# Cross attention and a routed FFN: TensorE's filler products in the attention loop are left out

### Which function is being tuned?

```python
def _L0_xattn_ref(input1, input2, ...):          # input1 = layernorm(x), 256x512 a batch
    theta_x = einsum('ld,bdt->btl', theta_w, input2) + theta_b
    phi_x = einsum('ld,bdt->blt', phi_w, input1) + phi_b[:, None]
    scores = einsum('btl,bls->bts', theta_x, phi_x)     # 512x512
    p = softmax(scores, axis=-1)
    g_x = einsum('ld,bdt->btl', g_w, input1) + g_b
    t_x = einsum('bts,bsl->blt', p, g_x)
    mu, var = mean and variance of t_x over (1, 2)
    h = relu((t_x - mu) * rsqrt(var + LN_EPS) * ln_gamma + ln_beta)
    return einsum('ol,blt->bot', out_w, h) + out_b + input2
x = x + _L0_xattn_ref(_layernorm(x), ctx_2048, ...)
# router: softmax of xt @ gate_w.T, the top 8 of 32 experts, weights normalised
# every expert: silu(xt @ w_gate) * (xt @ w_up), then @ w_down
x = x + _L0_ffn_ref(_layernorm(x), gate_w, w_gate, w_up, w_down)
```

### What does the change do?

The fillers are products of a zero matrix with zeros (bf16, 128x128 by 128x512) into bank 0 of PSUM; nobody reads their result. Their two calls with `FILL` are removed. This takes three products out of steps 1 to 7 and two out of steps 1 to 6, 33 in all. Those with `FILL_LAST`, in steps 7 and 8, stay (four and two products). No wait, no other instruction and no buffer changes.

```diff
-    FILL, FILL_LAST = (3, 2), (2, 4)
+    FILL_LAST = 2, 4
@@
                 if prev:
                     if not cur:
                         keep_clock(WARM)
-                    else:
-                        fill(FILL[0])
                     if is_last(b):
                         mean_of_means()
                         fill(FILL_LAST[1])
@@
                 if cur and nxt:
-                    if prev:
-                        fill(FILL[1])
                     mean_of_means()
```

### What does the profiler show before the change?

One profiled execution on the slowest core, in us unless ns is written; L12 is line 12 of the kernel. 1 busy time (PEld: TensorE's weight loads), 2 busy tenths in 40 slices (PEclk: granted clock), 3 DMA queues, 4 the chain that ended last, 5 costly groups with the idle time before them and its releaser, 6 DMA issues.

```text
span 758.7 us, 24265 instructions
## 1 busy us (share of the span) xinstructions
PE 708.8 (93%) x3682; PEld 584.4 (77%) x3683; DVE 566.7 (75%) x1355; ACT 434.8 (57%) x1047; POOL 380.1 (50%) x297
## 2 busy tenths in 40 slices
PE   7999999988788799999999999999999999999994
PEld 5466555656667688889988999889988889888993
DVE  4578888878655488677877878877887778767882
ACT  1775666662035366556666666666667566656662
POOL 2006777767776434443544544434553455444554
PEclk9999999999799999999999999999999999999997
DMA  8996777587898999999999999999999999999995
GB/s 297 361 335 234 261 269 288 215 289 273 291 299 188 184 211 224 218 202 237 215 225 240 225 211 238 224 251 228 244 236 245 211 229 248 243 210 227 220 155 79
DMA packets 174405, 179.85 MB, mean 237 GB/s; under 512 B 36864, under 2 KB 128768, under 8 KB 174368
## 3 DMA queue, kind: packets, MB, share of 16 engines
q0 software_dynamic: 30976, 73.48, 43.0%
q1 hardware_dynamic: 118240, 67.67, 35.1%
q10 hardware_dynamic: 25152, 38.30, 15.6%
HBM read 92.25 MB, written 87.13 MB: 236 GB/s over the span
## 4 chain that ended last, share of the span: by engine, by line
SPq 38%; PE 23%; issue 18%; DMA 7%; POOL 7%; ACT 4%; DVE 2%; ACTq 1%; DVEq 1%; POOLq 0%
SPq L320 23%; SPq L325 8%; POOL x_sorted L512 6%; SPq L439 5%; PE bank L1532 3%; PE bank L1533 3%; PE bank L1539 3%; DMA x_sorted<-xn_kept,slots 3%; DMA x_all<-x_sorted 2%; PE bank L1325 2%; DMA x_sorted<-prob,last_slots 1%; PE bank L1504 1%; ACT prob L670 1%; PE bank L1505 1%; PE bank L1506 1%
## 5 line engine op out<-in xcount | busy, mean ns | idle before, releaser
L569 POOL DMA_INDIRECT out_dram<-ctx_all,x_all x144 | 243.2, 1689 | 276.7 <-issue 131.5
L1532 PE MATMUL bank<-gu_hi,xT_hi 128*128 x576 | 194.7, 338 | 2.1 <-ACT xT_hi L800 1.2
L1533 PE MATMUL bank<-gu_lo,xT_hi 128*128 x576 | 195.6, 340 | 0.0
L813 ACT ACTIVATE ctx_all<-bank 128x512 f32<-128x512 f32 x144 | 86.0, 597 | 104.9 <-issue 78.9
L512 POOL DMA_INDIRECT x_sorted<-xn_kept,slots x96 | 100.0, 1042 | 86.7 <-issue 82.0
L1539 PE MATMUL bank<-gu_hi,xT_lo 128*128 x576 | 137.9, 361 | 0.0
L1208 DVE STREAM_TRANSPOSE x_all<-x_all 128x512 f32<-128x512 f32 x146 | 103.9, 712 | 26.5 <-DMA x_all<-x_sorted 22.2
L1255 DVE SCALAR_TENSOR_TENSOR probT<-probT,x_all,bank 128x192 f32<-128x192 f32 x144 | 59.5, 413 | 79.3 <-ACT probT L821 70.5
L1532 PEld LDWEIGHTS bank<-gu_hi,xT_hi 128*128 128x128 f32 x576 | 108.5, 188 | 10.7 <-issue 5.0
L1533 PEld LDWEIGHTS bank<-gu_lo,xT_hi 128*128 128x128 f32 x576 | 108.4, 188 | 5.6
L800 ACT ACTIVATE xT_hi<-x_all 128x512 fp32r<-128x512 f32 x146 | 91.7, 628 | 34.7 <-DVE x_all L1208 34.6
(11 more groups left out here) (222 smaller groups left out, 1109.7 us busy)
## 6 DMA issues: line engine op xcount, KB each, us to landing
x_all<-x_sorted SPq DMA_DIRECT2D x578, 64.0 KB
gu_raw<-in_w_gate_up_dram ACTq DMA_DIRECT2D x28, 768.0 KB
down_raw<-in_w_down_dram ACTq DMA_DIRECT2D x28, 512.0 KB
x_sorted<-pad_rows SPq DMA_DIRECT2D x1, 8720.0 KB, 31.3
x_all<-in_x_dram SPq DMA_DIRECT2D x8, 512.0 KB, 4.9
ctx_all<-in_ctx_dram SPq DMA_DIRECT2D x8, 512.0 KB, 6.6
out_dram<-x_all SPq DMA_DIRECT2D x8, 512.0 KB, 5.9
gu_raw<-in_w_gate_up_dram SPq DMA_DIRECT2D x4, 768.0 KB
```

What stands on the lines that cost most here:

```text
L569: pool.indirect_dma_start(out=out, out_offset=bass.IndirectOffsetOnAxis(ap=xw[:, k, E:E + 1].bitcast(I32), axis=0), in_=y_sb[:, i, :], in_ ...
L813: act_e.activation(y_sb[:, i, :], bank[6 + i % 2][:], ACT.Copy).then_inc(S["y_evac"], 1)
L1532: pe.matmul(out_gu, xT_hi[:, s, c * P:(c + 1) * P], gate_up(gu_hi, c), start=(c == 0), stop=False)
L1533: pe.matmul(out_gu, xT_hi[:, s, c * P:(c + 1) * P], gate_up(gu_lo, c), start=False, stop=False)
```

### How fast was the old version?

| | |
|---|---|
| median of three runs | 762.87 us |
| span of the profiled execution | 758.7 us |
| mean granted clock of TensorE | 0.984 |
| TensorE busy | 708.8 us (93%) |
| VectorE busy | 566.7 us (75%) |
| ScalarE busy | 434.8 us (57%) |
| GpSimd busy | 380.1 us (50%) |
| filler products (L1305) in the whole execution | 39, median 379 ns each |

### Faster or slower?

New time over old: 1.0081, so slower.

The changed kernel takes 766.65 us, the median of 20 runs (759.67 to 774.24), against 759.03 us of the kernel before (20 runs, 754.67 to 763.58). The ratio is 1.0081, with a 95% interval of 1.0058 to 1.0104: it is slower, by 0.8%. Ratios in this document are estimated from the fast runs alone, those within 1.5% of the fastest of their kernel (one of these 20, at 774.24 us, is a slow one, and so are two of the runs that kept only the two fillers behind the transposes), so they are not the quotients of the medians (here 1.010). The profiled execution has a span of 767.0 us at a mean granted clock of 0.960; the one before had 758.7 us at 0.984.

What follows compares the result with a forecast made beforehand. The prediction took TensorE to work through almost the whole 21.3 us loop step. Savings of 0.06 us a step, and perhaps 0.3 us in the first, summed to about -0.5 us: likeliest 762.5 us, range 759.0 to 771.0.

Steps and rivals of the forecast that it cites:

- the fillers lay inside waits: Attention loop: the five fillers hide TensorE's waits for VectorE, so removing them gives back at most 0.06 us in a step.
- the 1.0 and 0.4 us: Predicted TensorE waits without fillers: about 1.0 us before the transposes, 0.40 us before the product of the means.
- The prediction's sum for the engines alone: Loop steps: 0.06 us a step and perhaps 0.3 us in the first, about -0.5 us, less than 0.1%.
- the likelihood of the clock's fall: Attention loop: new idle may lower TensorE's clock; a repeated fall was held possible, not likely; slower had chance 0.28.
- The other anchor: Stretch with TensorE busy for 0.50 of 2 us: clock said to fall to half there, staying 0.50 through 2.00 busy us.
- The likeliest time: Whole kernel: 762.5 us without the fillers; chance 0.65 of staying within 0.5%.
- The size of a fall: One clock fall inside the loop: estimated at 1 to 3 us; in four or more steps, 771 us.

### Why was the prediction wrong: the waits were read rightly, the clock was not?

**The main cause.** Without the fillers, TensorE's granted clock falls from 2.4 to 1.2 GHz in the router's logits or at the start of the score products behind them, in four or five of the seven steps, and stays there through much of the score products. In the first trace of the changed kernel five of seven rows of score products took 5.05 to 6.59 us, where each took 3.68 us before; from about 118 to 124.7 us, for example, the granted clock was 0.50 of full speed. A second trace of it shows four such rows. The mean granted clock over the runs went from 0.979 (46 runs beside the experiments) to 0.967 (20 runs), and the kernel from 759.03 to 766.65 us (ratio 1.0081, 1.0058 to 1.0104). With the fillers of steps 1 to 6 put back, and only those of step 7 left out, all seven rows took 3.68 us again and the ratio was 0.998 (0.995 to 1.001).

**Right: the fillers lay inside waits.** The prediction held that the three ahead of the transposes and the two behind them hide waits for VectorE and give back next to nothing. The trace after agrees: where the fillers stood TensorE now waits for VectorE, 0.41 to 0.60 us (once 1.56 us) for the normalised tokens and 0.28 or 0.29 us for the statistics of the value product. These holes are mostly shorter than the 1.0 and 0.4 us that the prediction had worked out, so it is not their size that made it wrong. With only the three ahead of the transposes left out, and the clock still up, the scores of step 6 began at 137.27 us against 137.14 us before. With only step 7's fillers left out, its three were replaced by a wait (1.23 us where 0.63 us had been left), and the time did not move beyond its interval. The prediction's sum for the engines alone, -0.5 us, can't be told from 0 by any run.

**Wrong: the step that failed was the likelihood of the clock's fall.** The prediction named the fall as the way to the slow side, with four or more falls at 771 us, but gave the slow side only 0.28 and left the clock out of its likeliest time, because before the change the clock had kept 1.00 through 30 to 35 us with TensorE busy for 3.76 of 5 us. That was a stretch in which only a product of one column stood between the hole, 1.24 us, and the scores. The stretch in the loop is another: after the hole come transposes, then the product of one column, then the logits, sixteen products of 32 columns as the trace lists them, and only then the scores. In 114 to 118 us of the changed kernel TensorE is listed as busy for 3.12 of 4 us, a share of 78% against 75% in the stretch that had kept its clock, and it lost it. A busy share from the trace was no safe guide, and one hole that had done no harm was no proof for another with other neighbours. The length of the single wait was no guide either: with only the two fillers behind the transposes the clock held through a wait of 1.59 us, and with only the three ahead of them it fell after one of 0.28 us. I compared idle time and busy shares of stretches with other work in them. Which part of the stretch decides is not shown.

The other anchor was misread too. The prediction took 191 to 193 us of the kernel before, with 0.50 of 2 us busy, for the case in which the clock fell. But the clock stands at 0.54 in that row because it had fallen at its start, at about 191.2 us. Ahead of that fall stood transposes behind a wait of 1.06 us and logits of 32 columns, as in the loop, and then about 1.5 us of idle, more than the loop has there:

```profile
186.37 1.11 PE L1442 MATMUL bank<-ident,prob 128*128 128x128 f32 x8 [1.06 <-DVE prob L1091]
187.71 1.97 PE L1454 MATMUL bank<-gateT,xnTb 128*128 128x32 f32 x16 [0.23 <-ACT xnTb L707]
...
189.00:191.00 2.00, 0.68 (x7) 0.57 (x6) 1.97 (x6) 0.00 (x0) 2.00 (x1) 1.00 0.27 21
```

The likeliest time, 762.5 us, was 0.4 us under the 762.87 us that three runs had given for the kernel before; over 20 runs that kernel takes 759.03 us, and the change added 7.6 us to it by the medians, about 6 us by the ratio. That 766.65 us lies within the range of 759 to 771 us is owed to the range's upper end, which priced four or more falls at about 8 us, and not to the likeliest time. That price came out near the truth partly by luck, as a fall cost more in the products and a part of it was given back.

**The size of a fall.** I had estimated 1 to 3 us each. The five long rows cost 1.37 to 2.91 us each, 10.3 us together, and the logits ahead of them 1.7 us more, 11.9 us in all. The product behind the scores of step 7 began 8.57 us later than before (170.90 against 162.33 us), 0.24 us of which stood there already at the scores of step 1, ahead of any missing filler: so about 3.6 us were given back. In the second trace it began 8.44 us later (170.77 us), and the first expert product 8.5 us later (218.88 against 210.34 us). The likely reason for what was given back is that TensorE is not alone in setting the step. Sixteen scatters of GpSimd, one every 1.26 us, take 20.2 of its 21.3 us, and VectorE and ScalarE wait for them to land; in the loop (from 73 us to 158 us before and to 165 us after) these waits went from 9.6 us (5.1 and 4.5) to 4.1 us (1.6 and 2.5) as TensorE became late. That reading is from the traces; no run changed the scatters. Over the runs, the time at the low clock in the whole kernel, taken as twice what the mean clock lacks of 1 times the time, went from about 31 to 51 us. The Trainium skill, in "TensorE: Matmul & The Clock Gate", section "Terms", puts the penalty at that time multiplied by the share of pulses withheld; for 20 us more at half rate this makes an estimate of 10 us. The medians differ by 7.6 us, and the missing 2.4 us are of the order of what the first trace shows as given back.

**The rival on amount.** It could have been the amount of work in a step that holds the clock, wherever it stands. With the same five fillers moved behind the scores, three of seven rows were long (5.38 us each), and the kernel took 769.89 us (1.0127, 1.0083 to 1.0171). Filler work a few us behind the thin stretch doesn't protect it, or much less: the mean clock was 0.972, against 0.967 without any and 0.979 before.

**What stays open.** In the first trace of the changed kernel the first expert product came 13.1 us later, 4.5 us more than the scores of step 7 explain. There TensorE had waited 2.53 us for the statistics (0.63 us before), behind a wait of VectorE of 3.00 us for scatters to land (1.70 us before), and then the clock fell once more and the last steps' logits and output projection took 3.62 us each in place of 1.97 and 1.88 us. The second trace has neither this wait nor this fall, so it is not part of every execution, and no run shows whether the change brings it about. The span was only 8.3 us longer; the second stage was 4.8 us shorter. In the eight traces of this study that stage lasts 543 to 548 us, in no order with the first, so I take it for the scatter of executions, without having shown it. And why three fillers ahead of the transposes and two behind them do better than five ahead and none behind (ratio 1.0039, 1.0012 to 1.0066) is measured but not explained; of the 5.6 us by which the experts began later in that trace, 4.5 us arose behind the scores of step 7, where VectorE waited 5.32 us for scatters.

### What carries over to other kernels?

Work that nobody reads, placed inside a wait, cost nothing here that could be told from 0, and it was worth several us in the dense products after it: before it is taken out, look at the granted clock in the whole stretch around it, with its small products and transposes, and not at the wait alone. When the clock is the risk, count how often the stretch comes back and price each fall from the full-rate duration of what stands behind it (here 3.68 us became up to 6.59 us). And take more than one execution: the same kernel fell in different steps in two traces.

### What did the runs show of the hardware?

- The clock fell just before 118 us in the first trace of the changed kernel, although TensorE's longest wait from 112 to 118 us was 0.59 us, and it was listed as busy for 3.12 of the last 4 us. In the kernel before it had passed through waits of 1.24 us (ahead of 32.90 us) and 1.36 us (ahead of 155.39 us) at 1.00.
- The stretches show two levels: 1.00 in 112 to 116 us and 0.50 through 118 to 124 us; the values between (0.96 and 0.83) belong to the two stretches in which the clock switched. The Trainium skill, in "TensorE: Matmul & The Clock Gate", section "What's actually happening", says that in three measured kernels the ratio was only ever one of two values, half or full; this trace agrees.
- Where the fall comes varies with the execution: the long scores are those of steps 2, 4, 5, 6 and 7 in one trace of the changed kernel, and of steps 3, 4, 5 and 7 in another. The Trainium skill, in the same page and section, says of the rise at a kernel's start that the same kernel shows it after a different number of products from run to run; here the same is seen of falls in the middle of a kernel.
